# Last chunk of a two-layer recurrent kernel: down projection by tiles of 128 rows, with layer 1 of a tile placed beside the down projection of the next ones

## What was changed

In the last chunk both output products come first, and the down projection then goes tile by tile: tile 0 both halves, tile 1, and so on. All six down units and both output units have to be in SBUF for that: besides the four ring buffers they lie in the idle input buffer, in the first ring buffer once the first output product has read it, and in the buffer of the transposed normed input, which the up products have finished with. Layer 1 of a tile (norm, transposes, gate product, dot products, softmax) is put between the down projections of the later tiles. Its window statistics are worked out by pairs of tiles. Some buffers of layer 1 become three instead of two or get a place of their own in the last chunk; the last addition goes from GpSimd to VectorE; the norm's inverse root on GpSimd takes two tiles at once in the other chunks. The diff, cut to its core:

```diff
+    LC = NCH - 1
+    DOT_BANKS = (0, 1, 2, 3)
+    NUM_BANKS = (4, 0, 4, 6)
+    last_g1 = [_r(trs[:, 2 * i:2 * i + 2, :], "p a t -> p (a t)") for i in range(NT)]
+    last_gwT = [gwT[:], h_sb[:, 0, :].rearrange("p (g t) -> p g t", g=GB)]
+    onesb = _r(gwT[:], "p g t -> p (g t)").bitcast(F32)[:, 0:128]
+    xn0_flat = _r(xn0T[:], "p b t -> p (b t)").bitcast(F32)
+    last_tg = [tg[0][:], tg[1][:], xn0_flat[:, 0:D], xn0_flat[:, D:2 * D]]
     def xtile(c, j):
         return xbuf[c % 2][:, j, :]
+    idle_x = _r(xbuf[(LC + 1) % 2][:], "p j d -> p (j d)").bitcast(BF16)
+    last_home = {20: ring[0][:], 21: ring[1][:], 22: ring[2][:], 23: ring[3][:],
+                 24: idle_x[:, 0:4096], 25: idle_x[:, 4096:8192], 26: ring[0][:], 27: _r(xn0T[:], "p b t -> p (b t)")}
+    last_sem = {24: q["ld_o"], 25: q["ld_d3"], 27: q["ld_d5"]}
...
+        def load_last(u):
+            src, _ = unit_bf(u)
+            sem = last_sem[u] if u in last_sem else ld[0 if u == 26 else u % NR]
+            e.dma_start(out=last_home[u], in_=src).then_inc(sem, 16)
...
+        wait_consumed(e, LC * NU + 16)
+        load_last(20)
+        e.wait_ge(q["x2_p"], 4 * LC - 2)
+        load_last(24)
+        wait_consumed(e, LC * NU + 17)
+        load_last(21)
+        store(4 * LC - 2)
+        wait_consumed(e, LC * NU + 18)
+        load_last(22)
+        wait_consumed(e, LC * NU + 19)
+        load_last(23)
+        store(4 * LC - 1)
+        load_last(25)
+        load_last(27)
+        e.wait_ge(q["o_mm"], 8 * LC + 4)
+        load_last(26)
         for i in range(NT):
-            store(4 * (NCH - 1) + i)
+            t = 4 * (NCH - 1) + i
+            e.wait_ge(q["x2_d"], i + 1)
+            e.dma_start(out=out_d[t * 128:(t + 1) * 128, :], in_=last_tg[i]).then_inc(st[t % 2], 16)
         for b in range(2):
...
+        def last_rstd(j):
+            e.wait_ge(q["bn1_d"], 4 * LC + j + 1)
+            fence(e.tensor_scalar(pv_[:, 0:1], mv1[:, j:j + 1, 1], 1e-5, None, ALU.add))
             rsqrt(rstd1[:, j:j + 1], pv_[:, 0:1], 1, "r1_p")
+        def last_stats(p):
+            a, b = 2 * p, 2 * p + 2
+            if p == 0:
+                e.wait_ge(q["den_mm"], LC)
+                e.wait_ge(q["mg_d"], 4 * LC)
+                e.tensor_copy(w5[:, 0:1], w5[:, NT:NT + 1])
+            e.wait_ge(q["m2_a"], 4 * LC + b)
+            fence(e.tensor_scalar(pv_[:, 0:2], m2[:, a:b], 1e-24, None, ALU.max))
+            rsqrt(inv[:, a:b], pv_[:, 0:2], 2, None)
+            e.tensor_tensor(mag[:, a:b], pv_[:, 0:2], inv[:, a:b], ALU.mult).then_inc(q["mag_p"], 1)
+            fence(e.tensor_scalar(pa_[:, 0:2], m2[:, a:b], 1e-12, None, ALU.is_gt))
+            fence(e.tensor_tensor(inv[:, a:b], inv[:, a:b], pa_[:, 0:2], ALU.mult))
+            e.tensor_scalar(esc[:, a:b], inv[:, a:b], 2.0, None, ALU.mult)
+            e.wait_ge(q["w_a"], LC + 1 + p)
+            fence(e.tensor_tensor(c1s[:, a:b], inv[:, a:b], w5[:, 1 + a:1 + b], ALU.mult))
+            e.tensor_scalar(c2s[:, a:b], w5[:, 1 + a:1 + b], 0.4, None, ALU.mult)
+            e.tensor_scalar(c1s[:, a:b], c1s[:, a:b], 0.6, None, ALU.mult).then_inc(q["st_p"], 1)
...
+        for j in range(3):
+            last_rstd(j)
+        last_stats(0)
+        last_rstd(3)
+        last_stats(1)
...
+        def last_x1_flip(j):
+            e.wait_ge(q["ap1_d"], 4 * LC + j + 1)
+            if j > 0:
+                e.wait_ge(q["x1_ev"], 4 * LC + j)
+            else:
+                e.wait_ge(q["gw_ev"], 4 * LC - 1)
+            flip(0, lambda b: xnt[j % 2][:, b * 128:(b + 1) * 128], "x1_tp")
+        def last_e_flip(j):
+            e.wait_ge(q["e_d"], 4 * LC + j + 1)
+            if j > 0:
+                e.wait_ge(q["dif_ev"], 4 * LC + j)
+            else:
+                e.wait_ge(q["gw_ev"], 4 * LC)
+            flip(1, lambda b: eT[:, b, j * 128:(j + 1) * 128], "e_tp")
+        def last_den(p):
+            e.wait_ge(q["w_a"], LC + 1 + p)
+            if p == 0:
+                e.wait_ge(q["g0_a"], 8 * LC + 6)
+            else:
+                e.wait_ge(q["gw_ev"], 4 * LC + 1)
+            o = ps[:, 1 - p, 0:2]
+            e.matmul(o, mcat[:, 0:128], w5[:, 1 + 2 * p:3 + 2 * p], start=True, stop=False)
+            e.matmul(o, mcat[:, 128:256], w5[:, 2 * p:2 * p + 2], start=False, stop=True).then_inc(q["den_mm"], 1)
...
+        def last_od():
+            c = LC
+            for h2 in range(2):
+                wait_last_landed(e, 20 + 4 * h2)
+                if h2 == 0:
+                    e.wait_ge(q["out_d"], 8 * c + 8)
+                wv = last_home[20 + 4 * h2].rearrange("p (i e) -> p i e", i=DB)
+                for j in range(NT):
+                    if h2 == 1 or j >= 2:
+                        e.wait_ge(q["s_ev"], 8 * c + 4 * h2 + j - 1)
+                    else:
+                        e.wait_ge(q["tg_d"], 4 * c)
+                    for i in range(DB):
+                        m = e.matmul(ps[:, 6 + j % 2, :], trs[:, i, j * 128:(j + 1) * 128], wv[:, i, :],
+                                     start=(i == 0), stop=(i == DB - 1))
+                    m.then_inc(q["o_mm"], 1)
+            e.wait_ge(q["h_d"], 24 * c + 24)
+            def down(j, h2, v):
+                u = 21 + 4 * h2 + v
+                if j == 0:
+                    wait_last_landed(e, u)
+                elif j >= 2 and v == 0:
+                    e.wait_ge(q["g0_a"], 8 * c + 2 * (j - 2) + h2 + 1)
+                wv = last_home[u].rearrange("p (b e) -> p b e", b=8)
+                for b in range(8):
+                    m = e.matmul(ps[:, 2 * (j % 2) + h2, :], h_sb[:, 8 * v + b, j * 128:(j + 1) * 128], wv[:, b, :],
+                                 start=(v == 0 and b == 0), stop=(v == 2 and b == 7))
+                if v == 2:
+                    m.then_inc(q["dn_mm"], 1)
+            for j in range(2):
+                for h2 in range(2):
+                    for v in range(3):
+                        down(j, h2, v)
+            last_x1_flip(0)
+            for v in range(3):
+                down(2, 0, v)
+            last_e_flip(0)
+            down(2, 1, 0)
+            down(2, 1, 1)
+            last_x1_flip(1)
+            down(2, 1, 2)
+            f1(c, 0, 6)
+            down(3, 0, 0)
+            last_e_flip(1)
+            down(3, 0, 1)
+            down(3, 0, 2)
+            dots(c, 0, DOT_BANKS[0])
+            last_x1_flip(2)
+            down(3, 1, 0)
+            down(3, 1, 1)
+            last_e_flip(2)
+            down(3, 1, 2)
+            last_den(0)
+            f1(c, 1, 6)
+            dots(c, 1, DOT_BANKS[1])
+            last_x1_flip(3)
+            f1(c, 2, 6)
+            last_e_flip(3)
+            gws(c, 0, DOT_BANKS[0])
+            f1(c, 3, 6)
+            dots(c, 2, DOT_BANKS[2])
+            dots(c, 3, DOT_BANKS[3])
+            gws(c, 1, DOT_BANKS[1])
+            num(c, 0, NUM_BANKS[0])
+            last_den(1)
+            num(c, 1, NUM_BANKS[1])
+            gws(c, 2, DOT_BANKS[2])
+            num(c, 2, NUM_BANKS[2])
+            gws(c, 3, DOT_BANKS[3])
+            num(c, 3, NUM_BANKS[3])
...
+        def last_residual(j, h2):
+            c = LC
+            n = 8 * c + 2 * j + h2
+            half = slice(h2 * 512, (h2 + 1) * 512)
+            e.wait_ge(q["g0_a"], n + 1)
+            e.wait_ge(q["s_ev"], 8 * c + 4 * h2 + j + 1)
+            e.tensor_tensor(t1[h2][:], kvs[:, 4 * h2 + j, :], g0[h2][:], ALU.mult).then_inc(q["t1_d"], 1)
+            e.wait_ge(q["t1_d"], n + 1)
+            e.tensor_tensor(xtile(c, j)[:, half], xtile(c, j)[:, half], t1[h2][:], ALU.add).then_inc(q["x1_d"], 1)
+            e.wait_ge(q["x1_d"], n + 1)
+            e.bn_stats(bst1[:, j, 6 * h2:6 * h2 + 6], xtile(c, j)[:, half]).then_inc(q["bs1_d"], 1)
+            if h2 == 1:
+                e.wait_ge(q["bs1_d"], n + 1)
+                e.bn_aggr(mv1[:, j, :], bst1[:, j, :]).then_inc(q["bn1_d"], 1)
...
+        def gw_evict(c, i, bank):
             t = 4 * c + i
             e.wait_ge(q["gw_mm"], t + 1)
-            if t > 0:
+            if c == LC and i > 0:
+                e.wait_ge(q["num_mm"], t - 1)
+            elif t > 0:
                 e.wait_ge(q["num_mm"], t)
-            e.tensor_copy(gwT[:], ps[:, 4 + i % 2, :].rearrange("p (g t) -> p g t", g=GB)).then_inc(q["gw_ev"], 1)
+            w = last_gwT[i % 2] if c == LC else gwT[:]
+            if c == LC and i == 1:
+                e.wait_ge(q["dn_mm"], 8 * NCH)
+            e.tensor_copy(w, ps[:, bank, :].rearrange("p (g t) -> p g t", g=GB)).then_inc(q["gw_ev"], 1)
+        def last_window_sum(p):
+            e.wait_ge(q["den_mm"], LC + 1 + p)
+            o = rden[:, 2 * p:2 * p + 2]
+            e.tensor_scalar_max(o, ps[:, 1 - p, 0:2], 1e-8).then_inc(q["den_d"], 1)
+            e.wait_ge(q["den_d"], 2 * LC + 2 * p + 1)
+            e.reciprocal(o, o).then_inc(q["den_d"], 1)
...
+        def last_trajectory(c, i):
+            t = 4 * c + i
+            e.wait_ge(q["num_mm"], t + 1)
```

(142 more changed lines are left out.)

158 lines of the change are left out of this document (67 added, 91 removed).

## The program it belongs to

```python
xn = layernorm(x)
k, v, r = xn @ Wk.T, xn @ Wv.T, sigmoid(xn @ Wr.T)
# scan over rows: wkv = state + eu * kv ; state = decay * state + kv   (kv = k * v)
s = (r * wkv) @ Wo.T
h = silu(xn @ wg.T) * (xn @ wu.T)                 # hidden 3072, weights int8-valued, scaled by 1/127
x = x + s * silu(h @ wd.T)

xn = layernorm(x)
diffs = xn[1:] - xn[:-1]                          # windows of the last 8
normed = diffs / norm(diffs)                      # 0 where the norm is under 1e-6
combined = pos_weights * tanh(2 * norm(diffs))
g_weights = softmax(2 * cosine(normed, guidance)) # over 512 guidance vectors
blended = 0.6 * normed + 0.4 * (g_weights @ guidance)
s = (blended * combined).sum(window) / max(combined.sum(window), 1e-8)
g = silu(xn @ (ternary(weight) * scale).T)
x = x + s * g
```

## Where the time went without the edit

| what | value |
| --- | --- |
| timed runs: median of 3 (lowest to highest) | 2100.38 us (1850.04 to 2127.97) |
| profiled execution | 1836.03 us |
| its span, the slowest of 8 cores | 1834.0 us (cores 1824.7 to 1834.0) |
| TensorE matmul busy | 1772.4 us, 97% |
| VectorE, ScalarE, GpSimd busy | 726.2, 521.5, 256.7 us |
| mean granted TensorE clock of that core | 0.989 |
| share of the chain that ended last | TensorE 94%, DMA 3%, GpSimd 1%, VectorE 1% |
| a 1 MB load of down weights, issue to landing (median) | 5.1 us |

### One profiled run, no edit

How to read it: one execution, slowest core, us unless ns; L and a number is a source line. 1 busy time by engine, 2 the same in 40 slices (tenths; PEclk the granted TensorE clock), 3 DMA queues, 4 the chain that set the end, 5 groups by cost and what they waited for, 6 DMA issues and landing times.

```text
span 1834.0 us, 25587 instructions; the slowest of 8 cores (1824.7 to 1834.0 us)
## 1 busy us (share of the span) xinstructions
PE 1772.4 (97%) x8894; PEld 826.3 (45%) x8894; DVE 726.2 (40%) x1247; ACT 521.5 (28%) x775; POOL 256.7 (14%) x541
## 2 busy tenths in 40 slices
PE   5998999999999999999999999999999999999975
PEld 2443454444444444444444444444444444444432
DVE  2363635434253433433444333443335343352133
ACT  2332233222423223322332223322242322322122
POOL 1101121112110121111210102011100011010022
PEclk9999999999999999999999999999999999999988
DMA  8999889887887867667556664334343443434301
GB/s 153 206 199 197 160 139 201 186 169 165 165 192 171 178 168 191 167 158 194 171 171 175 170 194 157 136 138 162 131 156 126 156 164 123 142 117 138 127 1 46
DMA packets 48220, 287.16 MB, mean 157 GB/s; under 512 B 5728, under 2 KB 6112, under 8 KB 25056
## 3 DMA queue, kind: packets, MB, share of 16 engines
q1 hardware_dynamic: 33840, 190.08, 31.1%
q0 software_dynamic: 14112, 95.43, 30.9%
q10 hardware_dynamic: 144, 0.03, 0.0%
HBM read 336.90 MB, written 44.04 MB: 208 GB/s over the span
## 4 chain that ended last, share of the span: by engine, by line
PE 94%; DMA 3%; POOL 1%; issue 1%; DVE 1%; ACT 0%; POOLq 0%; DVEq 0%; SPq 0%; ACTq 0%
PE ps L573 34%; PE ps L526 18%; PE ps L635 18%; PE ps L620 6%; PE ps L463 6%; PE ps L500 3%; PE ps L444 3%; PE ps L390 2%; DMA ring<-w_gu 1%; DMA tg<-wlT 1%; PE ps L495 1%; PE ps L491 1%; DMA xa<-x 0%; PE ps L473 0%; PE ps L476 0%
## 5 line engine op out<-in xcount | busy, mean ns | idle before, releaser
L573 PE MATMUL ps<-xn0T,ring 128*128 128x512 bf16 x3072 | 687.3, 380 | 10.0 <-ACT sgt L1052 5.0
L573 PEld LDWEIGHTS ps<-xn0T,ring 128*128 128x128 bf16 x3072 | 299.2, 98 | 368.9 <-issue 18.0
L526 PE MATMUL ps<-xn0T,ring 128*128 128x512 bf16 x1536 | 340.3, 381 | 1.4 <-ACT xn0T L941 1.4
L635 PE MATMUL ps<-ring,h 128*128 128x512 bf16 x1536 | 336.4, 379 | 0.0
L838 DVE TENSOR_TENSOR h<-ps,sgt 128x512 bf16<-128x512 f32 x192 | 132.6, 691 | 484.9 <-PE ps L573 388.2
L1052 ACT ACTIVATE sgt<-ps 128x512 bf16<-128x512 f32 x192 | 114.7, 598 | 460.4 <-PE ps L573 459.3
L526 PEld LDWEIGHTS ps<-xn0T,ring 128*128 128x128 bf16 x1536 | 149.7, 98 | 178.2 <-issue 5.6
L635 PEld LDWEIGHTS ps<-ring,h 128*128 128x128 bf16 x1536 | 149.4, 98 | 176.3
L463 PE MATMUL ps<-wl_tern,xn1T 128*128 128x512 bf16 x512 | 117.3, 383 | 0.0
L620 PE MATMUL ps<-ring,trs 128*128 128x512 bf16 x512 | 113.1, 379 | 0.0
L712 DVE TENSOR_TENSOR kvs<-ps,kc 128x512 bf16<-128x512 f32 x64 | 44.1, 690 | 149.9 <-PE ps L526 149.6
(11 more groups left out here) (136 smaller groups left out, 1269.2 us busy)
## 6 DMA issues: line engine op xcount, KB each, us to landing
ring<-b_gu SPq DMA_DIRECT2D x54, 1024.0 KB, 5.3
ring<-w_gu POOLq DMA_DIRECT2D x42, 1024.0 KB, 13.8
ring<-b_kvr SPq DMA_DIRECT2D x36, 768.0 KB, 4.5
ring<-w_d POOLq DMA_DIRECT2D x24, 1024.0 KB, 10.9
ring<-b_d SPq DMA_DIRECT2D x24, 1024.0 KB, 5.1
ring<-w_kvr POOLq DMA_DIRECT2D x28, 768.0 KB, 9.0
out<-tg SPq DMA_DIRECT2D x32, 512.0 KB, 7.0
b_gu<-ring SPq DMA_DIRECT2D x12, 1024.0 KB, 9.8
```

The costliest lines, as they stand in the source:

```text
L526: m = e.matmul(ps[:, KVR_BANKS[n % 6], :], wv[:, k, i, :], xn0T[:, i, :], start=(i == 0), stop=(i == DB - 1))
L573: m = e.matmul(ps[:, (2 * hb + k) % 4, :], wv[:, hb % 2, k, i, :], xn0T[:, i, :], start=(i == 0), stop=(i == DB - 1))
L635: m = e.matmul(ps[:, j, :], h_sb[:, 8 * v + b, j * 128:(j + 1) * 128], wv[:, b, :], start=(v == 0 and b == 0), stop=(v == 2 and b == 7))
```

## Timing with the edit

Run time went down by 1.3%.

| what | before | after |
| --- | --- | --- |
| timed runs: median (lowest to highest) | 1975.21 us (1834.71 to 2127.97), 4 runs | 1813.03 us (1811.26 to 1814.65), 4 runs |
| ratio after to before | | 0.9874, 95% interval 0.9855 to 0.9892 |
| profiled execution, its span | 1836.03, 1834.0 us | 1814.65, 1812.2 us |
| TensorE matmul busy | 1772.4 us | 1766.4 us |
| GpSimd busy | 256.7 us | 222.3 us |

The kernel became 1.26% faster. Some runs of the kernel before were disturbed and took over 2000 us; the ratio leaves them out, and it is the ratio, not the medians, that is to be explained.

A forecast was written before the change was run, and what follows sets the result against it. TensorE, busy for 97% of the span, was taken as the bound. Last down matmul near 1765, plus about 69 behind it, less 17.7 of waits gives 1817; plus 3, 1820 us. Range 1808 to 1842, upper end widened to 2115.

The forecast's parts named there:

- the finish: At the kernel's end, the last addition moves from GpSimd (2.34 us) to VectorE and gains about 1 us, held by rounding.
- 17.7 us of waits: TensorE's three largest waits behind the last down matmul (7.6 + 5.9 + 4.2) are filled by other tiles' matmuls.
- 3 us back: Behind the last down matmul: 3 us added for the fourth tile's chain, VectorE's queued trajectories and slow last eight matmuls.
- About 10 us of work: Layer 1's 16 gate matmuls, 8 dot products and 48 transposes move ahead of the last down matmul, ending near 1765.
- The way to slower: Resident weights land late in the last stage, 5.1 us for each of four loads, no wait filled: 1864 us; slower 0.05.
- The upper end of 2115 us: For timed runs: the range's top, raised from 1842 because earlier runs spread from 1850 to 2128 us.

## Afterwards

### Why the prediction was right in kind and wrong in size

The forecast was a gain of 0.8%, no change at the 2% level. The kernel became 1.26% faster (ratio 0.9874, 0.9855 to 0.9892), within that level but by more than was forecast. The main cause is that layer 1 of the last chunk, which ran by itself behind the last down matmul for 79.3 us, now takes 49.6 us there. Of the difference, 8.6 us of work moved ahead of that matmul, and 21.1 us are gone from the last stage (from the start of the last chunk's output product to the end, 134.7 and 113.6 us): TensorE waits 8.6 us in it instead of 19.5, its matmuls take 98.9 us instead of 102.6, and from the last matmul to the end of the span pass 6.0 us instead of 12.4, because VectorE and not GpSimd ends the kernel.

The sum of the prediction took a span of 1834.0 us to 1820; it became 1812.2, 7.8 less. The step that failed is the finish: the prediction put it at 1 us and left it to the rounding, and 6.4 were measured. Rounding in the sum (0.7 us) and an earlier start of the stage (0.7) make up the rest. Ahead of the finish the total was met by luck: the prediction took off 17.7 us of waits and put 3 us back for what would still wait or run slowly, 14.7 net. The stage did lose 14.7 us there, but as 10.9 of waits and 3.8 of matmul time.

- **The finish was the term that was mis-sized.** The prediction gave the move of the last addition from GpSimd to VectorE about 1 us, from the 2.34 us that the addition takes on GpSimd (on VectorE it takes 1.23). It was worth 6.4 us. From the end of that addition to the end of the span pass 8.3 us where GpSimd does it and 3.0 where VectorE does, though the store goes out on SyncE's queue in both and takes 2.6 us to land. With only this one addition put back on GpSimd the last stage of the changed kernel took 6.4 us more (ratio to the kernel before 0.9918 instead of 0.9874); with the additions alone moved to VectorE the kernel before became 0.38% faster (0.9962, 0.9949 to 0.9974). The traces show where the time goes: at the end of the program each engine has a record named DRAIN, and GpSimd's ends 8.1 us after its last instruction, VectorE's together with its last instruction. Before, all engines and the landed store stood until GpSimd's DRAIN was over; in the changed kernel it is over 22 us before the end. Why it is so long on GpSimd stays open.
- **The waits were over-counted.** The prediction took all of the three largest waits, 17.7 us, as filled. Of 19.5 us, 10.9 went, and 8.6 stayed where the prediction, with its 3 us put back, had room for some 5. The chains of the first tiles are covered, but those of the last tiles run through VectorE's queue. There TensorE waits 3.02 us for the window sum of the last two tiles, whose step on VectorE stands behind the first tile's trajectory (its window sum times its gate) and addition, and 2.04 for an eviction behind the second tile's.
- **The clock was counted as a cost and was a gain.** The prediction put 3 us back for the fourth tile's chain, for the trajectories queued ahead of it on VectorE, and because the last eight matmuls, slow before, would again follow a wait; it counted no gain from the clock. Slow groups are still there (3.60 and 3.41 us for eight matmuls), but there are fewer: in the stage, matmul time fell by 3.8 us. In the kernel before, 16 matmuls took 5.14 us after waits of 3.6, 2.3, 1.3 and 1.7 us, in a stretch with a granted clock of 0.76; with those waits filled by idle matmuls the same 16 took 3.62 at a clock of 1.00, and the kernel took 0.28% less although its chains had not moved. So these waits on TensorE cost their own length and then a stretch in which the clock stands at the lower of its two levels, 1.2 and 2.4 GHz (eight matmuls in 3.53 us, 1.89 with the wait filled). That agrees with the Trainium skill (TensorE: Matmul & The Clock Gate, "What's actually happening"), which has the clock follow how busy the engine has lately been. Not every wait costs this: in the changed kernel 16 matmuls behind one wait of 1.85 us took 3.61 us. Nor is the price the same each time: in the kernel before, the last eight matmuls took 1.90 to 3.54 us on the eight cores, behind a wait of 4.5 us on each.
- **Half of the gain ahead of the finish needs the layer beside the down projection.** With resident weights, tile order and all else kept, but layer 1 behind the last down matmul, the stage took 7.1 us more (120.7 instead of 113.6) and TensorE waited 14.4 us. The other 7.6 or so of the 14.7 us are there without it: when the last down matmul ends, the norms of three tiles are ready, and the statistics go by pairs. What each of these is worth was not separated; the additions on VectorE have a part in it too, as alone in the kernel before they took 1.7 us out ahead of the last matmul's end.
- **About 10 us of work move ahead of the last down matmul: near enough.** From the start of the stage that matmul ended 64.0 us in, not 55.4, so 8.6 us later. At the rate that the prediction names, 0.218 us a matmul and a quarter of it for a transpose of 128 columns, the work it lists comes to 7.9 us and not 10; in its sum the 10 us leave one side and stand on the other, so the end does not hang on them.
- **The way to slower did not come.** The prediction's rival was weights that land late, with an end at 1864 us; its sum counts the 10 us that move ahead twice (1765 + 79 + 20, where 69 was left), and 1854 would have been right. The latest load took 12.5 us instead of a median of 5.1, and lay ready some 8 us before its first use; TensorE has 0.0 us of wait at the down projection.
- **The range.** The forecast of 0.8% sets a span of 1820 us against the execution's 1836.03; against the span of 1834.0 it is 0.76%. The upper end of 2115 us was taken from the spread of the earlier runs and not from the rows. The runs of the changed kernel lie within 1811 and 1815 us, inside the 1808 to 1842 that the sum itself gave.

The new form of the norm's inverse root on GpSimd in the other chunks shows no gain: from 600 to 1690 us GpSimd is busy for 20.6 us less, but TensorE is busy all the time in both traces. That TensorE waits only behind the last down matmul holds for the last stage and not for the whole kernel: ahead of 600 us it waits some 30 us in both traces, which the change does not touch.

### What to carry to other kernels

When an engine's work is done by itself at the end of a kernel, price three things from the trace: its waits, the slow matmuls behind those waits, and the time from each engine's last instruction to the end of the span. Put work that is ready beside the last dense stage, and then look at the queue of the engine that the last chains go through, as the waits that stay are there. Do not let GpSimd be the last engine at work if another can do its last step. By the 8.1 us of its DRAIN it can set the end of the kernel even where another engine works on for up to some 5 us after it (8.3 less 3.0); that is an estimate from these traces, and no run here has such a case.

### What the runs showed of the hardware that was not expected

An end on GpSimd: 8.3 us from its last addition to the end of the span, on all eight cores, against 3.0 where the last addition is VectorE's. It was so in all six kernels that were profiled. The records of the program's last line show it (duration in ns, start in us), of the kernel before and then of the changed one:

```profile
L1111 POOLq EVENT_SEMAPHORE  x2: 17/17/17, 1833.8 to 1833.9; - x2
...
L1111 POOLq DRAIN  x1: 10459/10459/10459, 1823.3 to 1823.3; - x1
L1111 SPq DRAIN  x1: 7/7/7, 1828.4 to 1828.4; - x1
```

```profile
L1374 POOLq DRAIN  x1: 8571/8571/8571, 1781.7 to 1781.7; - x1
...
L1374 DVEq DRAIN  x1: 1236/1236/1236, 1808.0 to 1808.0; - x1
L1374 SPq DRAIN  x1: 7/7/7, 1812.0 to 1812.0; - x1
```

In the kernel before, GpSimd's DRAIN begins with its last addition and ends at 1833.8 us, 8.1 us after that addition; the semaphores that close the program follow at once. SyncE, its store landed, had come to its own DRAIN at 1828.4. In the changed kernel GpSimd's DRAIN ends at 1790.3, again 8.1 us after its last instruction, but long before the end, and VectorE's ends with its last addition at 1809.2.

The softmax matrix on VectorE, 128x256 values, takes 0.41 us, or 2.40 while GpSimd adds. Its rows in the kernel before, first with GpSimd idle and then beside an addition:

```profile
1789.69 0.41 DVE L757 TENSOR_SCALAR mg<-mcat_s,rsum,c2s 128x256 bf16<-128x256 f32 x1 [0.18 <-DVE rsum L748]
...
1795.61 2.35 POOL L346 TENSOR_TENSOR tg<-tg,xb 128x1024 f32<-128x1024 f32 x1 [11.90 <-DVE tg L779]
1795.70 2.40 DVE L757 TENSOR_SCALAR mg<-mcat_s,rsum,c2s 128x256 bf16<-128x256 f32 x1 [0.18 <-DVE rsum L748]
```

The second begins 0.09 us after GpSimd's addition and ends 0.14 us after it. In the changed kernel, where GpSimd no longer adds, all four take 0.41:

```profile
L938 DVE TENSOR_SCALAR mg<-mcat_s,rsum,c2s x4: 412/412/413, 1770.2 to 1791.1; 128x256 bf16<-128x256 f32 x4
```

The Trainium skill (SBUF — State Buffer, "Who interferes with whom") says that a VectorE instruction in a two-port mode, which a tensor_scalar can enter, shares a pair of ports with GpSimd, and that whichever issues first holds the pair for its whole instruction while the other waits. These rows agree with it; in which mode this instruction ran no row shows. The effect was worth little here: with the additions moved in the kernel before, TensorE's wait ahead of the last product fell by 0.65 us (4.49 to 3.84), since the addition then took VectorE's own time.
